# Gather semaphores by tile parity, and a wait for tile k-2, in a relational graph layer

## The chip, the cores and the metric

The kernel runs on one core of one Trainium2 chip. The metric is the device time of one execution in microseconds (us). Before the change it is 2786.23 us, the median of three runs (2786.18 to 2788.09).

## The reference

The layer takes 6250 nodes with 128 features each and 200000 edges (a source, a destination and one of 16 relations each). Cut to what matters, with `src`, `dst`, `rel` per edge:

```
h      = relu(layernorm(x))
dots   = sum((h[src] @ tokeys.T) * relations[rel] * (h[src] @ toqueries.T)) / 128
values = exp(dots);  values = values / (sum of values over edges of the same (src, rel))
output[rel, src] += values * h[dst]          # segment sum over the edges
weights = einsum('rb,bij->rij', comps, bases_w)
out     = x + relu(sum over r of weights[r] @ output[r])
```

## The kernel before

The work has two stages. In the **first stage** the nodes are taken in 49 blocks of 128, and the edges in 50 chunks. For each block TensorE multiplies the normalised rows with all 16 relation weights and SyncE stores the products as a table `Z_messages` in device memory: row `node*16 + relation`, 128 floats, and one last row of zeros. Beside it the edges are sorted into 49 buckets by source block. GpSimd scatters a window of records per chunk with an indirect DMA (`scatter`, L354). Each scatter waits until the one before has landed (L352), and then GpSimd's sequencer raises the counter `pool_go` (L353) before the DMA. A last scatter (L376) writes end marks, which are the number of the zero row.

Then a few small VectorE instructions (L566 to L576, each waiting for the one before, on the semaphore `nt`) work out for each bucket how many tiles of 128 edges it has: at least 32 (`FLOOR`), at most 36 (`G`). TensorE turns these into one row `ROWI`: the number of tiles of each bucket, and two running totals of 16 per tile, one over even buckets and one over odd ones.

In the **second stage** the 49 buckets are worked through in order. For bucket b:

- VectorE works out the row numbers of its edges (`IDX`, L622). The unused places of a bucket's last tiles hold the number of the zero row.
- GpSimd, in `gather` (L388), loads the number of tiles, waits for `IDX` and until the buffer is free (bucket b-2 was added up), raises `pool_go`, and issues one indirect DMA per tile (`tile`, L396 to L398). Each brings 128 rows of `Z_messages`, 64 KB, into `Gbuf[b % 2]`, and adds 16 to a semaphore when it has landed. Before the change this is `gat[b % 2]`: one semaphore for even buckets and one for odd ones. Tiles 0 to 31 are always issued, tiles 32 to 35 behind nested comparisons (L401). Between two gathers of a bucket there is no wait.
- TensorE, VectorE and ScalarE meanwhile build one-hot matrices and weights of the bucket (`tables`, `sum_counts`, `lookups`, `weighted_onehot`).
- TensorE, in `aggregate` (L1086), waits until all gathers of the bucket have landed and adds them up in 36 matrix products (L1093). It does this one step late: in step b it aggregates bucket b-1. VectorE's `finish` (L679) adds x and SyncE stores the block (L283).

Each engine runs its own program, in the order in which it is written, and they meet only at semaphores. GpSimd's program of the second stage holds nothing but these gathers, in a loop of two buckets per turn. A sequencer reads the program and hands instructions to the engine. In the trace, instructions of the sequencer carry a q (POOLq).

Of the kernel before, what the change touches and what calls it, by code (L numbers as in the profile page):

```python
# [32 lines left out]
def program(nc, x, src, dst, rel, tokeys, toqueries, relations, comps, bases_w, out):  # L33
# [8 lines left out]
    NB = -(-N // P)  # L42
# [7 lines left out]
    G = 36  # L50
    BCAP = G * P
    STRIDE = 2 * BCAP
    FLOOR = 32
# [8 lines left out]
    with ExitStack() as ctx:  # L62
        def sb(name, shape, dt):
            return ctx.enter_context(nc.sbuf_tensor(name, shape, dt))

        def sem(name):
            return ctx.enter_context(nc.semaphore(name))
# [92 lines left out]
        NT = sb("NT", [NB, 6], F32)  # L160
        NTI = sb("NTI", [NB, 2], I32)
        ROWI = sb("ROWI", [1, 3 * NB + 1], I32)
        upto16 = sb("upto16", [NB, NB], F32)
        PARI = sb("PARI", [NB, 2], I32)
# [35 lines left out]
        s = {n: sem("s_" + n) for n in names}  # L200
        zst = [s["zst0"], s["zst1"]]
        rl = [s["rl0"], s["rl1"]]
        gat = [s["gat0"], s["gat1"]]
# [29 lines left out]
        def dyn(i):  # L233
            return not isinstance(i, int)
# [73 lines left out]
        def _(pool):  # L308
# [78 lines left out]
            with pool.If(bad < 1):  # L387
                def gather(b, par):  # L388
                    n = pool.value_load(ROWI[0:1, bass.ds(b, 1)], min_val=FLOOR, max_val=G)  # L389
                    pool.wait_ge(s["idx"], b + 1)  # L390
                    if dyn(b) or b >= 2:
                        pool.wait_ge(s["acc"], b - 1)

                    pool.sem_inc(s["pool_go"], 1)

                    def tile(k):  # L396
                        g.indirect_dma_start(Gbuf[par][:, k, :], None, Z, bass.IndirectOffsetOnAxis(IDX[par][:, k:k + 1], 0))\  # L397
                            .then_inc(gat[par], 16)  # L398

                    def tail(k):  # L400
                        with pool.If(n > k):  # L401
                            tile(k)
                            if k + 1 < G:
                                tail(k + 1)

                    for k in range(FLOOR):
                        tile(k)
                    tail(FLOOR)

                for p in range(2):  # L410
                    g.memset(Gbuf[p], 0.0).then_inc(s["marks_sb"], 1)
                pool.wait_ge(s["marks_sb"], 3)
                gather(0, 0)
                gather(1, 1)
                with pool.Fori(1, (NB - 1) // 2) as j:
                    gather(j * 2, 0)
                    gather(j * 2 + 1, 1)
                gather(NB - 1, 0)
# [10 lines left out]
        def _(dve):  # L429
            v = nc.vector  # L430
            cnt = {}

            def chain(ins, name):

                cnt[name] = cnt.get(name, 0) + 1
                ins.then_inc(s[name], 1)
                dve.wait_ge(s[name], cnt[name])
# [129 lines left out]
            chain(v.tensor_scalar(NTI[:, 0:1], NT[:, 0:1], float(P - 1), None, ALU.add), "nt")  # L567
            chain(v.tensor_scalar(NTI[:, 1:2], NTI[:, 0:1], 7, None, ALU.logical_shift_right), "nt")
            chain(v.tensor_scalar(NT[:, 1:2], NTI[:, 1:2], float(FLOOR), None, ALU.max), "nt")
            chain(v.tensor_scalar(PARI[:, 1:2], PARI[:, 0:1], 1, None, ALU.bitwise_and), "nt")  # L570
            chain(v.tensor_tensor(NT[:, 3:4], NT[:, 1:2], PARI[:, 1:2], ALU.mult), "nt")
            chain(v.tensor_tensor(NT[:, 2:3], NT[:, 1:2], NT[:, 3:4], ALU.subtract), "nt")

            chain(v.tensor_scalar(NT[:, 4:5], MX[:], float(WIN), None, ALU.is_gt), "nt")
# [343 lines left out]
        def _(pe):  # L918
# [101 lines left out]
            pe.wait_ge(s["rec_sb"], NCH)  # L1020
            pe.wait_ge(s["v"], NCH)

            pe.wait_ge(s["nt"], 10)
            t_.matmul(bank[3][0:1, 0:NB], NT[:, 1:2], identf[0:NB, 0:NB], start=True, stop=True)
            for p in range(2):
                t_.matmul(bank[3][0:1, (1 + p) * NB:(2 + p) * NB], NT[:, 2 + p:3 + p], upto16[:], start=True, stop=True)
# [5 lines left out]
            with pe.If(bad < 1):  # L1032
                def turn_records(b, par, rl_total):
                    pe.wait_ge(rl[par], rl_total)
                    if dyn(b) or b >= 1:
                        pe.wait_ge(s["ri"], b)
                    if dyn(b) or b >= 2:

                        pe.wait_ge(s["w"], b * 10 - 10)
                    pe.sem_inc(s["pe_go"], 1)  # L1040
                    t_.transpose(bank[3][:, 0:G], RL[par][:], identf[0:G, 0:G]).then_inc(s["rl_t"], 1)

                def tables(b, par):
                    pe.wait_ge(s["ohn"], b + 1)
                    pe.wait_ge(s["ohr"], b + 1)
                    if dyn(b) or b >= 1:
                        pe.wait_ge(s["ow"], b * 9)
                    for k in range(9):
                        n = min(8, G - k // 2 * 8)
                        mm = t_.matmul(bank[k % 2][0:n * R, :],  # L1050
                                       OHR[par][:, k // 2 * 8:k // 2 * 8 + n, :].rearrange("p k r -> p (k r)"),
                                       OHN[par][:, 4 * k:4 * k + 4, :].rearrange("p k n -> p (k n)"),
                                       start=(k < 2), stop=True, skip_group_check=True)
                    mm.then_inc(s["cnt"], 1)

                    if dyn(b) or b >= 1:
                        pe.wait_ge(s["oht"], b * 3)
                    pe.wait_ge(s["ord"], b + 1)
                    for k in range(G // 2):
                        mm = t_.transpose(bank[TPB[k // 8]][:, :].bitcast(BF16)[:, k % 8 * P:(k % 8 + 1) * P],  # L1060
                                          ORD[:, 2 * k:2 * k + 2, :, :].rearrange("p k x r -> p (k x r)"), identb[:])
                    mm.then_inc(s["tp"], 1)

                def sum_counts(b):
                    pe.wait_ge(s["v"], NCH)
                    pe.wait_ge(s["cx"], b + 1)
                    if dyn(b) or b + 1 < NB:

                        pe.wait_ge(s["ri"], b + 2)
                    pe.wait_ge(s["vr"], b + 1)  # L1070
                    t_.matmul(VT, VR[:].rearrange("p t r -> p (t r)"), identf[:], start=True, stop=True)
                    t_.matmul(CNT, RS[:].rearrange("p t r -> p (t r)"), CX[:], start=True, stop=True).then_inc(s["cs"], 1)

                def lookups(b):
                    pe.wait_ge(s["oht"], b * 3 + 3)
                    pe.wait_ge(s["bd"], b * 2 + 2)
                    for k in range(5):
                        if k >= 2:
                            pe.wait_ge(s["ow"], b * 9 + 2 * k - 2)
                        for m in range(4 if k < 4 else 2):  # L1080
                            mm = t_.matmul(bank[LKB[k % 2][m // 2]][:, m % 2 * 2 * P:(m % 2 + 1) * 2 * P], ORT[:, 4 * k + m, :],  # L1081
                                           BD[:].rearrange("p t n -> p (t n)"), start=(m % 2 == 0), stop=True,
                                           skip_group_check=True)
                        mm.then_inc(s["lk"], 1)

                def aggregate(b, par):  # L1086
                    g_total = pe.value_load(ROWI[0:1, bass.ds(b + (1 + par) * NB, 1)], min_val=16 * FLOOR, max_val=16 * G * (NB + 1) // 2)
                    pe.wait_ge(s["ow"], b * 9 + 9)
                    pe.wait_ge(gat[par], g_total)
                    if dyn(b) or b >= 1:  # L1090
                        pe.wait_ge(s["o"], b)
                    for k in range(G):
                        mm = t_.matmul(bank[2][:, 0:EMB], OW[:, k, :], Gbuf[par][:, k, :],  # L1093
                                       start=(k == 0), stop=(k == G - 1))
                    mm.then_inc(s["acc"], 1)

                def stepb(b, par, rl_total):
                    if dyn(b) or b + 1 < NB:
                        turn_records(b + 1, 1 - par, rl_total)
                    if dyn(b) or b < NB:  # L1100
                        tables(b, par)
                        sum_counts(b)
                    if dyn(b) or b >= 1:
                        aggregate(b - 1, 1 - par)
                    if dyn(b) or b < NB:
                        lookups(b)

                turn_records(0, 0, 16)
                stepb(0, 0, 16)
                stepb(1, 1, 32)  # L1110
                with pe.Fori(1, (NB - 1) // 2) as j:
                    stepb(j * 2, 0, j * 16 + 16)
                    stepb(j * 2 + 1, 1, j * 16 + 32)
                stepb(NB - 1, 0, 0)
                stepb(NB, 1, 0)
# [49 lines left out]
```

## Time and profile before

| | |
|---|---|
| time, median of 3 | 2786.23 us |
| time of the profiled execution | 2787.04 us |
| span of the profiled execution, first to last instruction | 2785.3 us |
| first gather starts | 777.34 us |
| last gather starts | 2765.66 us |
| gathers | 1593, in 49 buckets |
| GpSimd busy | 1733.6 us, 62% of the span |
| TensorE (matrix products) busy | 1644.4 us, 59% |
| VectorE busy | 1647.4 us, 59% |
| ScalarE busy | 473.1 us, 17% |

PE is TensorE's products, PEld its weight loads, DVE is VectorE, ACT ScalarE, POOL GpSimd, SP SyncE. A gather's record covers the time in which GpSimd makes its descriptors. The data land later. "Idle before, releaser" says how long an engine stood idle before an instruction and what ended that; "issue" is time in which it waited for nothing that the profile shows. Times are counted from the first instruction.

### The profile page before, as it was taken

The page shows a single profiled execution, that of the slowest core. Times are in us where ns is not written, and L with a number is a line of the kernel's source. Part 1 is how long each engine was busy: PE and PEld are TensorE (multiplying, and loading weights), DVE is VectorE, ACT ScalarE, POOL GpSimd, SP SyncE. Part 2 cuts the span into 40 slices and gives each one's busy share as a digit, 9 for nine tenths or more (in the row PEclk, how much of TensorE's full clock was granted, in tenths as well). Part 3 has the DMA queues.
Part 4 walks back from the last instruction along what each step waited for, and adds up shares of the span by engine and source line. Part 5 has one row for each costly group of instructions (what it writes and reads, how often), then busy time and mean ns, then how long its engine had stood idle before and what let it go on. Part 6 is the DMA issues. An engine that isn't in the chain of part 4 may idle for free.

```text
span 2785.3 us, 29351 instructions
## 1 busy us (share of the span) xinstructions
PE 1644.4 (59%) x8960; PEld 1219.2 (44%) x9010; DVE 1647.4 (59%) x2412; ACT 473.1 (17%) x897; POOL 1733.6 (62%) x1730
## 2 busy tenths in 40 slices
PE   1999999999744554454455435444543544454353
PEld 1666666666523333343334324333432433343243
DVE  5999999999665544544554454445445445544540
ACT  1333333333211101100110110011011001101100
POOL 1133333333367777777777777777777777777775
PEclk9788888888766666666666666666666766666666
DMA  3111112211112222222222222222222222222222
GB/s 98 77 77 77 77 77 83 85 79 77 58 46 54 55 55 54 55 55 55 54 54 55 54 55 55 54 54 55 55 53 55 55 55 53 55 55 54 54 55 42
DMA packets 71663, 169.01 MB, mean 61 GB/s; under 512 B 29075, under 2 KB 37468, under 8 KB 65217
## 3 DMA queue, kind: packets, MB, share of 16 engines
q0 software_dynamic: 52704, 106.67, 15.4%
q1 hardware_dynamic: 18940, 62.10, 6.0%
q8 instruction: 9, 0.15, 0.0%
q14 instruction: 10, 0.08, 0.0%
HBM read 112.09 MB, written 56.56 MB: 61 GB/s over the span
## 4 chain that ended last, share of the span: by engine, by line
POOL 53%; PE 24%; issue 18%; DVE 2%; DMA 2%; POOLq 1%; ACT 0%; SPq 0%; DVEq 0%; ACTq 0%
POOL arena L397 53%; PE bank L975 10%; PE bank L990 8%; PE bank L954 1%; PE bank L955 1%; DMA stage<-in_edge_type 1%; PE bank L982 1%; PE bank L983 1%; POOLq L389 1%; PE bank L1002 1%; PE bank L1003 0%; PE bank L1093 0%; DVE stats L467 0%; DMA bucket_streams<-arena,IDXW 0%; DVE SC L491 0%
## 5 line engine op out<-in xcount | busy, mean ns | idle before, releaser
L397 POOL DMA_INDIRECT arena<-Z_messages,IDX x1593 | 1504.1, 944 | 495.7 <-issue 485.1
L1093 PE MATMUL bank<-arena 128*128 128x128 f32 x3528 | 513.6, 319 | 759.2 <-DMA arena<-Z_messages,IDX 759.2
L1093 PEld LDWEIGHTS bank<-arena 128*128 128x128 f32 x3528 | 505.7, 234 | 769.5 <-issue 769.5
L679 DVE SCALAR_TENSOR_TENSOR O<-bank,X 128x128 f32<-128x128 f32 x49 | 14.3, 291 | 733.9 <-PE bank L1093 733.9
L354 POOL DMA_INDIRECT bucket_streams<-REC,IDXW x50 | 71.9, 1438 | 463.8 <-ACT REC L843 423.4
L899 ACT COPY pay_all<-bank 128x1024 bf16<-128x1024 bf16 x147 | 108.0, 807 | 1372.8 <-PE bank L1060 1346.1
L975 PE MATMUL bank<-pay_all,stage 125*128 125x98 f16 x1600 | 296.1, 359 | 0.6 <-ACT PFS L823 0.5
L671 DVE TENSOR_TENSOR arena<-stage,bank 128x512 f32<-128x512 bf16 x441 | 267.8, 679 | 0.3 <-PE bank L1081 0.2
L975 PEld LDWEIGHTS bank<-pay_all,stage 125*128 125x128 f16 x1600 | 236.7, 149 | 51.0 <-issue 0.8
L615 DVE TENSOR_TENSOR stage<-bank,NLF 128x4608 bf16<-128x4608 f32 x49 | 242.4, 4947 | 0.0
L990 PE MATMUL bank<-WT,HT 128*128 128x512 f32 x392 | 236.5, 757 | 0.0
L1050 PE MATMUL bank<-stage,OHR 128*128 128x512 bf16 (+1 forms) x392 | 180.7, 623 | 69.2 <-DVE arena L671 62.6
L1081 PE MATMUL bank<-pay_all 128*128 128x256 bf16 x882 | 135.8, 283 | 114.7 <-DVE arena L671 109.8
L630 DVE TENSOR_TENSOR pay_all<-bank,T 128x512 f32<-128x512 f32 x98 | 63.1, 686 | 198.8 <-PE bank L1050 198.8
L362 POOL TENSOR_TENSOR PR<-SO 128x128 f32<-128x128 f32 x49 | 133.4, 2723 | 71.9 <-ACT SO L830 70.5
L491 DVE TENSOR_TENSOR_SCAN SC<-restart,OHB 125x1568 f16<-125x1568 f16 x50 | 171.4, 3428 | 5.6
L890 ACT COPY ORD<-OHR 128x2304 bf16<-128x2304 bf16 x49 | 103.5, 2111 | 377.4 <-DVE OHR L613 377.4
L1081 PEld LDWEIGHTS bank<-pay_all 128*128 128x128 bf16 x882 | 75.1, 99 | 163.0 <-DVE arena L671 151.3
L990 PEld LDWEIGHTS bank<-WT,HT 128*128 128x128 f32 x392 | 92.5, 261 | 113.4 <-ACT stage L855 59.9
L525 DVE TENSOR_REDUCE RK<-M 125x32 f16<-125x1568 f16 x50 | 140.0, 2800 | 1.7
L855 ACT COPY stage<-bank 128x512 f32<-128x512 f32 x196 | 114.9, 586 | 121.9 <-PE bank L990 121.9
L1050 PEld LDWEIGHTS bank<-stage,OHR 128*128 128x128 bf16 (+1 forms) x441 | 56.0, 137 | 176.0 <-issue 119.7
(164 smaller groups left out, 1718.0 us busy)
## 6 DMA issues: line engine op xcount, KB each, us to landing
Z_messages<-stage SPq DMA_DIRECT2D x48, 1024.0 KB, 3.9
arena<-Z_messages,IDX POOLq DMA_INDIRECT x1593
out<-O SPq DMA_DIRECT2D x48, 64.0 KB
arena<-in_L_gnn_bases_w SPq DMA_DIRECT2D x1, 1024.0 KB, 23.6
RL<-bucket_streams SPq DMA_DIRECT2D x49, 18.0 KB
Z_messages<-stage SPq DMA_DIRECT2D x1, 848.0 KB
bucket_streams<-REC,IDXW POOLq DMA_INDIRECT x50, 3.0
stage<-in_src SPq DMA_DIRECT2D x1, 781.2 KB
```

The lines of the kernel that those rows point to most:

```text
L362: g.tensor_tensor(PR[par][:], SO[:, 0:P], SO[:, P:2 * P], ALU.mult).then_inc(s["prod"], 1)
L397: g.indirect_dma_start(Gbuf[par][:, k, :], None, Z, bass.IndirectOffsetOnAxis(IDX[par][:, k:k + 1], 0))\
L491: v.tensor_tensor_scan(SC[par][:].rearrange("p b t -> p (b t)"), restart[:].rearrange("p b t -> p (b t)"), OHB[par][:].rearrange("p b t -> ...
L525: v.tensor_reduce(RK16[:], M[:].rearrange("p b t -> p t b"), AX.X, ALU.add).then_inc(s["m_sum"], 1)
L615: v.tensor_tensor(OHN[par], over_b(iotaP, G), over_t(NLF[:], P), ALU.is_equal)\
L671: v.tensor_tensor(OW[:, n:n + 4, :], OHN[par][:, n:n + 4, :], bank[LKB[k % 2][h]][:, :].rearrange("p (t n) -> p t n", t=4), ALU.mult)\
L855: a.copy(ZS[par][:, k * 512:(k + 1) * 512], bank[4 + k % 2][:, :]).then_inc(s["z_sb"], 1)
L975: mm = t_.matmul(bank[2][:, 0:2 * NB], OHS[par][:, :, t], PAY[par][:, :, :, t].rearrange("p x b -> p (x b)"), start=(t == 0), stop=(t == T ...
L990: t_.matmul(bank[4 + k % 2][:, :], HT[par][:], WT[:, 4 * k:4 * k + 4, :].rearrange("p r i -> p (r i)"), start=True, stop=True).then_inc(s[ ...
L1050: mm = t_.matmul(bank[k % 2][0:n * R, :], OHR[par][:, k // 2 * 8:k // 2 * 8 + n, :].rearrange("p k r -> p (k r)"), OHN[par][:, 4 * k:4 * k ...
L1081: mm = t_.matmul(bank[LKB[k % 2][m // 2]][:, m % 2 * 2 * P:(m % 2 + 1) * 2 * P], ORT[:, 4 * k + m, :], BD[:].rearrange("p t n -> p (t n)") ...
L1093: mm = t_.matmul(bank[2][:, 0:EMB], OW[:, k, :], Gbuf[par][:, k, :], start=(k == 0), stop=(k == G - 1))
```

## The change

The two semaphores `gat` change their meaning: they count tiles with an even and with an odd number inside their bucket, over all buckets, not buckets with an even and an odd number. Each gather of tile k first waits until tile k-2 of the same bucket has landed. Tiles 0 and 1 of a bucket wait until all even, or all odd, tiles of the earlier buckets have. Where the total comes from a register (all buckets but the first) a step of `pool_go` stands between the wait and the gather, and GpSimd loads two more numbers from `ROWI` per bucket. `aggregate` waits for both totals. The totals are worked out anew, with one more VectorE instruction in the chain on `nt`.

```diff
@@ gather, on GpSimd
                     n = pool.value_load(ROWI[0:1, bass.ds(b, 1)], min_val=FLOOR, max_val=G)
+                    landed = None
+                    if dyn(b) or b >= 1:
+                        landed = [pool.value_load(ROWI[0:1, bass.ds(b - 1 + (1 + q) * NB, 1)], min_val=16 * FLOOR // 2,
+                                                  max_val=16 * G // 2 * NB) for q in range(2)]
                     pool.wait_ge(s["idx"], b + 1)
...
                     def tile(k):
+
+                        if landed is not None:
+                            pool.wait_ge(gat[k % 2], landed[k % 2] + 16 * (k // 2) if k >= 2 else landed[k % 2])
+                            pool.sem_inc(s["pool_go"], 1)
+                        elif k >= 2:
+                            pool.wait_ge(gat[k % 2], 16 * (k // 2))
                         g.indirect_dma_start(Gbuf[par][:, k, :], None, Z, bass.IndirectOffsetOnAxis(IDX[par][:, k:k + 1], 0))\
-                            .then_inc(gat[par], 16)
+                            .then_inc(gat[k % 2], 16)
@@ totals, on VectorE
-            chain(v.tensor_scalar(PARI[:, 1:2], PARI[:, 0:1], 1, None, ALU.bitwise_and), "nt")
-            chain(v.tensor_tensor(NT[:, 3:4], NT[:, 1:2], PARI[:, 1:2], ALU.mult), "nt")
+            chain(v.tensor_copy(NTI[:, 0:1], NT[:, 1:2]), "nt")
+            chain(v.tensor_scalar(PARI[:, 1:2], NTI[:, 0:1], 1, None, ALU.logical_shift_right), "nt")
+            chain(v.tensor_copy(NT[:, 3:4], PARI[:, 1:2]), "nt")
@@ TensorE
-            pe.wait_ge(s["nt"], 10)
+            pe.wait_ge(s["nt"], 11)
@@ aggregate, on TensorE
-                    g_total = pe.value_load(ROWI[0:1, bass.ds(b + (1 + par) * NB, 1)], min_val=16 * FLOOR, max_val=16 * G * (NB + 1) // 2)
+                    landed = [pe.value_load(ROWI[0:1, bass.ds(b + (1 + q) * NB, 1)], min_val=16 * FLOOR // 2,
+                                            max_val=16 * G // 2 * NB) for q in range(2)]
                     pe.wait_ge(s["ow"], b * 9 + 9)
-                    pe.wait_ge(gat[par], g_total)
+                    for q in range(2):
+                        pe.wait_ge(gat[q], landed[q])
```

## Rows read from the trace of the kernel before

**Rows 1.** The page, busy tenths of PE and POOL in 40 slices of 69.6 us.

```profile
PE   1999999999744554454455435444543544454353
POOL 1133333333367777777777777777777777777775
```

**Rows 2.** The page, the chain that ended last: shares by engine, then by line.

```profile
POOL 53%; PE 24%; issue 18%; DVE 2%; DMA 2%; POOLq 1%; ACT 0%; SPq 0%; DVEq 0%; ACTq 0%
POOL arena L397 53%; PE bank L975 10%; PE bank L990 8%; PE bank L954 1%; PE bank L955 1%; DMA stage<-in_edge_type 1%; PE bank L982 1%; PE bank L983 1%; POOLq L389 1%; PE bank L1002 1%; PE bank L1003 0%; PE bank L1093 0%; DVE stats L467 0%; DMA bucket_streams<-arena,IDXW 0%; DVE SC L491 0%
```

**Rows 3.** The page, groups: count | busy, mean ns | idle before, what ended it.

```profile
L397 POOL DMA_INDIRECT arena<-Z_messages,IDX x1593 | 1504.1, 944 | 495.7 <-issue 485.1
L1093 PE MATMUL bank<-arena 128*128 128x128 f32 x3528 | 513.6, 319 | 759.2 <-DMA arena<-Z_messages,IDX 759.2
```

**Rows 4.** Busy time of each engine in three stretches.

```profile
0.00:777.00 777.00, 689.87 (x3034) 473.97 (x3037) 684.56 (x707) 263.76 (x702) 229.51 (x137) 0.85 0.21 78
777.00:2765.00 1988.00, 943.90 (x5855) 734.75 (x5901) 962.51 (x1704) 209.31 (x195) 1502.84 (x1592) 0.67 0.22 55
2765.00:2786.00 21.00, 10.62 (x72) 10.46 (x72) 0.29 (x1) 0.00 (x0) 1.29 (x2) 0.73 0.23 13
```

**Rows 5.** Timeline mid-stage: start, us, engine, line, operation [idle before, releaser].

```profile
1504.23 0.94 POOL L397 DMA_INDIRECT arena<-Z_messages,IDX  x1 [0.30 <-issue]
1505.48 0.94 POOL L397 DMA_INDIRECT arena<-Z_messages,IDX  x1 [0.31 <-issue]
1506.73 0.94 POOL L397 DMA_INDIRECT arena<-Z_messages,IDX  x1 [0.30 <-issue]
1508.08 10.77 PE L1093 MATMUL bank<-arena 128*128 128x128 f32 x72 [14.75 <-DMA arena<-Z_messages,IDX]
```

**Rows 6.** Timeline at the end of the first bucket (33 tiles).

```profile
817.37 0.94 POOL L397 DMA_INDIRECT arena<-Z_messages,IDX  x1 [0.31 <-issue]
820.86 3.32 PE L1093 MATMUL bank<-arena 128*128 128x128 f32 x15 [11.23 <-DMA arena<-Z_messages,IDX]
```

**Rows 7.** Timeline at the end of the span.

```profile
2765.66 0.94 POOL L397 DMA_INDIRECT arena<-Z_messages,IDX  x1 [0.30 <-issue]
2771.33 10.62 PE L1093 MATMUL bank<-arena 128*128 128x128 f32 x72 [28.15 <-DMA arena<-Z_messages,IDX]
2781.99 0.29 DVE L679 SCALAR_TENSOR_TENSOR O<-bank,X 128x128 f32<-128x128 f32 x1 [37.46 <-PE bank L1093]
```

**Rows 8.** Chain of waits around two scatters and the marks: start, us, what.

```profile
749.65 2.18 DMA bucket_streams<-REC,IDXW
...
752.81 0.95 POOL bucket_streams L354
...
758.01 8.57 DMA bucket_streams<-arena,IDXW
766.58 0.02 issue
766.60 0.47 SPq L269
```

**Rows 9.** Chain of waits from the first IDX to the first gathers.

```profile
776.35 0.10 DVE IDX L622
776.45 0.03 issue
776.47 0.02 POOLq L394
776.49 0.85 issue
777.34 1.01 POOL arena L397
778.35 0.30 issue
778.65 0.96 POOL arena L397
```

**Rows 10.** Single lines of GpSimd's sequencer: count, ns min/median/max, first and last start.

```profile
L352 POOLq EVENT_SEMAPHORE  x5: 17/17/17, 107.7 to 751.9; - x5
L353 POOLq EVENT_SEMAPHORE  x50: 17/17/43, 103.2 to 751.9; - x50
L389 POOLq FUSED_REGOPS  x72: 42/147/158, 767.2 to 2712.3; - x72
L389 POOLq TENSOR_LOAD <-ROWI x49: 284/289/313, 766.8 to 2712.0; - x49
L394 POOLq EVENT_SEMAPHORE  x49: 17/17/43, 776.5 to 2712.6; - x49
L401 POOLq COMPARE_BRANCH  x74: 34/45/53, 802.1 to 2751.6; - x74
```

**Rows 11.** Timeline, the changed VectorE instruction and the copy to ROWI.

```profile
752.71 0.14 DVE L570 TENSOR_SCALAR PARI<-PARI 49x1 int32<-49x1 int32 x1
754.70 0.30 DVE L578 CAST ROWI<-bank 1x148 int32<-1x148 f32 x1 [0.93 <-PE bank L1027]
```

**Rows 12.** The page, DMA queue of GpSimd: packets, MB, share of 16 engines.

```profile
q0 software_dynamic: 52704, 106.67, 15.4%
```

## The prediction

> **What bounds the kernel now.** First the 40 slices of the page [rows 1]: up to the tenth, TensorE is at nine tenths; from the twelfth on it is at four to five and GpSimd stands evenly at seven. Then the chain that ended last [rows 2]: 53% of it is line L397, the gather, and most of its 18% of "issue" has the same source, as the groups show [rows 3]: 1593 gathers of 0.944 us, with 485.1 us of "issue" before them, 0.30 us each. So GpSimd puts out one gather per 1.25 us with nothing between them but a fixed step [rows 5], while TensorE waits 759.2 us for landings [rows 3]. In the second stage the engines other than GpSimd are busy at most 962.5 of 1988 us [rows 4]. Second stage = number of gathers x interval between gathers: 2765.66 - 777.34 = 1988.3 us for 1592 intervals, 1.249 us each [rows 7, 9]. Whatever lengthens the interval lengthens the kernel; whatever lengthens another engine's part of a bucket does not, until it passes 32.5 x 1.249 = 40.6 us.
>
> **What the change does to the interval.** Today gather k starts two intervals, 2.50 us, after gather k-2, whether that has landed or not. From now on it starts no sooner than
>
> landing of k-2 (L after its start) + restart of GpSimd after the landing (W).
>
> L. The trace has no row of a gather's landing, but TensorE's first product of a bucket starts when the last gather has landed. Gathers start on a grid of 1.249 us from 777.34, and the product at 1508.08 comes 1.35, 2.60 and 3.85 us after three of them [rows 5]. 1.35 is out, since even a small scatter needs 2.18 us to land [rows 8]; 2.60 belongs to the 584th gather, and 584 = 18 x 32 + 8 fits the end of a bucket. SyncE goes on 0.02 us after a landing [rows 8], TensorE perhaps 0.05 to 0.07 us, so L = 2.55, with bounds 2.50 and 2.60.
>
> W. Two places show GpSimd restarting with nothing in its queue. First gather: VectorE's IDX ends at 776.45, 0.03 us, the sequencer's step L394 0.02 us, then 0.85 us until the gather starts, 0.90 together [rows 9]. Scatter: this one already waits in today's kernel for the landing of the one before it. It starts at 749.65, lands 2.18 us later at 751.83, and the next starts at 752.81, 0.98 us after the landing [rows 8], with two sequencer steps, L352 and L353 [rows 10], where the new code needs one. The new wait with its `pool_go` step has the form of the first place, so W = 0.90, bounds 0.85 and 0.98. It is not zero because today's queue is the cover that hides it: the last comparison L401 is done at 2751.6 [rows 10], 11 gathers before the last one starts at 2765.66 [rows 7]. A sequencer that has to see a landing first can't run ahead.
>
> Here a page of the Trainium skill bears on L: "DMA: Bandwidth & Descriptors", section "Anatomy of one DMA — SWDGE (gpsimd) path", gives about 2.0 us and bytes at 436 GB/s for one such DMA, for 64 KB 2.15 us. The trace disagrees by 0.4 us (2.60 less the wake-up) and decides; with 2.15 the cycle below would be 3.05 us and the time an estimated 3285 us.
>
> Cycle: 2.55 + 0.90 = 3.45 us, in which two gathers start: the even one leads, the odd one follows 1.25 us later (GpSimd's own pace) and has its own cycle of the same length. The odd one needs no second restart on the path, since its sequencer steps lie while the even one runs. 1.73 us per gather instead of 1.249.
>
> **The sum.** A bucket of 32 tiles is 16 cycles. One of 33 is 17: its last tile is alone, because tile 0 of the next bucket is even too and waits for exactly this tile. 1593 = 49 x 32 + 25, which I take as 25 buckets with one tile more: 24 x 16 + 25 x 17 = 809 cycles. From the first gather's start to the last one's: 808 x 3.45 + 1.25 = 2788.9 us. In the first bucket the totals are constants and there is no `pool_go` step, at most 16 cycles; I count them alike.
>
> Slow tiles. A bucket's last tile reads the zero row many times, and then lands later: 3.49 us to the product in the first bucket [rows 6]. In a 33-tile bucket the next cycle waits for it. Between 0 and 0.9 us each; I take 0.6 (nearer to the row): 15 us. The last bucket's final tiles read only the zero row; today they pile up and the last one lands some 5.6 us after its start [rows 7]. Apart from each other they should land in 3 to 5 us: three cycles longer by 1.5 us, and 1.5 us less after the last start: +4.5 and -1.5.
>
> New distance from first to last start: 2788.9 + 15 + 4.5 = 2808 us; before 1988.3; +820. With -1.5 at the tail, +818.5 us.
>
> The rest costs nothing, with this cover. One more VectorE instruction on `nt`, 0.14 us and a wait [rows 11]: `ROWI` is written at 754.70, and SyncE goes on only at 766.60, when the marks have landed [rows 8]; 11 us of cover. Two more register loads per bucket on GpSimd: one load takes 0.29 + 0.15 us of L389 [rows 10], so with small steps some 1.1 us more. They lie between the last gather's hand-over and a landing over 2 us later; uncovered they would cost 48 x 1.1 = 53 us, half-covered about 14 to 25. TensorE's added load before `aggregate` (about 0.5 us) falls into its 759.2 us of waiting [rows 3], which grows. The aggregate's end, 10.62 us of products, an add and a store [rows 7], stays as it is. `Gbuf` is free in time: the products of bucket b-2 are over some 30 us before. GpSimd queues nothing but gathers behind the waiting one; for them wait TensorE, then `finish`, then SyncE's store: all shift by the same 16 to 17 us per bucket. DMA engines are no limit: GpSimd's queue takes 15.4% of them [rows 12].
>
> Profiled execution 2787.04 + 818.5 = 3605.5 us; the median of the runs before lies 0.8 us lower, so **3605 us**. Its own range: cycle from 2.50 + 0.85 = 3.35 (-81 us) to 2.60 + 0.98 = 3.58 (+105 us), and slow tiles and loads +-20: 3510 to 3730.
>
> **Rivals.**
> 1. The wait is served nearer to the engine: the gather is already handed over when the semaphore arrives, and only the fixed 0.30 us between two gathers [rows 9] remains after the landing. Cycle 2.55 + 0.02 + 0.30 = 2.87; 808 x 2.87 + 1.25 + 19.5 = 2340 us, +350, time about 3137 us. Against it: the step on `pool_go` stands between wait and gather, and both places with such a step show 0.85 us and more. It may hold in the first bucket (16 cycles, -9 us). Beside it stands "Perfetto Trace Analysis", section "DMA Instruction — SWDGE (GPSIMD)", of the Trainium skill: an instruction is decoded and pushed to a wait queue, and waits for its semaphores there. If this held for all gathers, the time would be that of this rival. Chance 0.12.
> 2. The lost lead exposes the sequencer's own work: all loads, branches and register steps at the head of a bucket come after the landing, about 0.3 + 3 x 0.5 = 1.8 us, and 0.2 us more per pair for the register steps ahead of each wait. 48 x 1.8 + 808 x 0.2 = 248 us more: 3850 us. For it: nothing in the rows shows how long the sequencer takes for one gather, because the queue was always full. Against it: the register steps of a tile need no landing and can be done before it. Chance 0.08.
> 3. Not slower: the wait is always met already. It decides where L + W is under two intervals, 2.50 us. Then the price is nought, and 3 us could come back at the end, where the piled-up tiles of the last bucket delay each other: 2784 to 2787 us. That needs a landing by 1.6 us after the start, or a landing queued behind others today that gets shorter with two in flight. Against it: the scatter, which flies alone, needs 2.18 + 0.98 = 3.16 us. The same time comes out if the totals were too low and the waits void; the arithmetic (n >> 1 odd tiles, the rest even, 16 each, summed up to b) gives the right ones. Chance 0.03.
>
> **How the numbers follow.** Forecast 0.74, rival 1 0.12, rival 2 0.08, rival 3 0.03, others 0.03 (a mixture of 1 and the forecast mostly). Range 3430 to 3740: it holds nearly all of the forecast's own range and some of the mixtures, and leaves out most of the three rivals. A change of under 0.2% (5.6 us) can't be told from none. Slower by more: 0.74 + 0.12 + 0.08 + 0.03 = 0.97; within it 0.02 and faster 0.01 share rival 3.
>
> **What would show it.** The idle time before L397 would no longer be 0.30 us of issue but in turn 0.30 and about 1.26 us (3.45 - 1.25 - 0.94), with a DMA landing as releaser; gathers at distances of 1.25 and 2.20 us; 1.73 us on average; L394-like steps of the sequencer before each gather. After a 33-tile bucket a gap of 3.45 us or more. The last comparison L401 would come a few us before the last gather, not 14. First gather at 777.3 as before. Wrong would be: alternate gaps under 0.9 us (rival 1), gaps even and both long (rival 2), or an unchanged grid (rival 3).

## The result, and the profile after

| | before | after |
|---|---|---|
| time, median | 2786.09 us (8 runs, 2785.03 to 2788.42) | 3561.35 us (8 runs, 3559.78 to 3562.67) |
| ratio | 1 | 1.2781 (95%: 1.2767 to 1.2795) |
| span of the profiled execution | 2785.3 us | 3559.1 us |
| first to last start of a gather | 1988.3 us | 3541.54 - 776.13 = 2765.4 us |

The forecast was 3605 us, range 3430 to 3740. The page of the changed kernel, groups (count | busy, mean ns | idle before, what ended it), answers to [rows 3]:

```profile
L407 POOL DMA_INDIRECT arena<-Z_messages,IDX x1593 | 1503.4, 944 | 1273.6 <-DMA arena<-Z_messages,IDX 883.1
L1106 PE MATMUL bank<-arena 128*128 128x128 f32 x3528 | 511.3, 318 | 1542.3 <-DMA arena<-Z_messages,IDX 1542.3
```

As many gathers, as busy as before; their idle time grew from 495.7 to 1273.6 us, by 777.9 us, where the time grew by 775.3 us. The landing of a gather now ends 883.1 us of it. In the chain that ended last GpSimd's 53% [rows 2] have become the DMA's:

```profile
DMA 54%; issue 20%; PE 19%; POOL 3%; POOLq 2%; DVE 1%; SPq 0%; ACT 0%; DVEq 0%; ACTq 0%
```

The cycle, in the chain of waits of the changed kernel, mid-stage (start, us, what). Nothing of this kind lay between two gathers before:

```profile
1500.72 2.52 DMA arena<-Z_messages,IDX
1503.24 0.02 issue
1503.26 0.02 POOLq L404
1503.28 0.54 issue
1503.82 0.03 POOLq L403
1503.85 0.18 issue
1504.04 2.51 DMA arena<-Z_messages,IDX
```

The gather that starts at 1500.72 has landed 2.52 us later. The sequencer's step L404 (`pool_go`, behind the wait) follows after 0.02 us. Then it needs 0.54 us before it does its next thing, the register step L403 of the next tile: this is the handing over of the gather. 0.22 us after that the gather starts. That is 0.80 us from landing to start (0.79 in the cycle before this one) and a cycle of 3.32 us.

Timeline over two ends of a bucket (start, us, engine, line, operation [idle before, releaser]): first one of 32 tiles, whose last three gathers start at 992.86, 994.11 and 996.17, then one of 33, whose last is at 1507.34. They answer to [rows 5]:

```profile
992.86 0.94 POOL L407 DMA_INDIRECT arena<-Z_messages,IDX  x1 [1.10 <-DMA arena<-Z_messages,IDX]
994.11 0.94 POOL L407 DMA_INDIRECT arena<-Z_messages,IDX  x1 [0.31 <-issue]
996.17 0.94 POOL L407 DMA_INDIRECT arena<-Z_messages,IDX  x1 [1.12 <-DMA arena<-Z_messages,IDX]
999.42 0.94 POOL L407 DMA_INDIRECT arena<-Z_messages,IDX  x1 [2.31 <-DMA arena<-Z_messages,IDX]
...
1504.04 0.94 POOL L407 DMA_INDIRECT arena<-Z_messages,IDX  x1 [1.12 <-DMA arena<-Z_messages,IDX]
1505.33 0.94 POOL L407 DMA_INDIRECT arena<-Z_messages,IDX  x1 [0.36 <-issue]
1507.34 0.95 POOL L407 DMA_INDIRECT arena<-Z_messages,IDX  x1 [1.06 <-DMA arena<-Z_messages,IDX]
1511.96 0.95 POOL L407 DMA_INDIRECT arena<-Z_messages,IDX  x1 [3.68 <-DMA arena<-Z_messages,IDX]
```

Distances go 1.25 and 2.06 us in turn, as forecast, and the gap behind the lone 33rd tile (1507.34) is 4.62 us. The gap of 3.25 us after 996.17 is charged to the landing, but the gather it would wait for, that of 994.11, landed near 996.6; this is the reading that needed an experiment.

One thing recurs that no step of the prediction has. For 14 of the gathers, the 114th and then one in 111 or 112, the hand-over takes 3.2 to 3.6 us instead of 0.54. In the chain of waits, one of them (the late gather starts at 1165.22):

```profile
1161.46 0.29 POOL arena L407
1161.75 3.26 issue
1165.01 0.03 POOLq L403
```

In the kernel before, the idle time between two gathers is never over 0.31 us: a queue that runs 11 gathers ahead hides such a hand-over, if there is one.

The end of the chain, answering to [rows 7]: from the last gather's start to TensorE's products are now 3.72 us, not 5.67, since the zero-row tiles no longer queue behind each other.

```profile
3541.54 3.48 DMA arena<-Z_messages,IDX
3545.02 0.24 issue
3545.26 10.49 PE bank L1106 x72
```

### The profile page after: what moved, and what is told of

Read it like the earlier page. It is cut to its first block, busy times and chain, and to the rows that moved or that the text cites. A ratio compares the mean times of both kernels' runs of the same rounds, so it can differ in the third digit from the quotient of the medians.

```text
span 3559.1 us, 32997 instructions
## 1 busy us (share of the span) xinstructions
PE 1636.4 (46%) x8960; PEld 1214.5 (34%) x9010; DVE 1647.3 (46%) x2413; ACT 473.1 (13%) x897; POOL 1733.3 (49%) x1730
## 4 chain that ended last, share of the span: by engine, by line
DMA 54%; issue 20%; PE 19%; POOL 3%; POOLq 2%; DVE 1%; SPq 0%; ACT 0%; DVEq 0%; ACTq 0%
DMA arena<-Z_messages,IDX 53%; PE bank L986 8%; PE bank L1001 6%; POOL arena L407 3%; PE bank L965 1%; PE bank L966 1%; DMA X<-in_x 1%; POOLq L403 1%; PE bank L993 1%; POOLq L392 1%; PE bank L994 1%; PE bank L1013 0%; POOLq L404 0%; PE bank L1014 0%; PE bank L1106 0%
## 5 line engine op out<-in xcount | busy, mean ns | idle before, releaser
L407 POOL DMA_INDIRECT arena<-Z_messages,IDX x1593 | 1503.4, 944 | 1273.6 <-DMA arena<-Z_messages,IDX 883.1
L539 DVE TENSOR_TENSOR stage<-iotaS,RK 125x4096 f16<-125x4096 f16 x50 | 114.6, 2292 | 1.7
```

## The experiments

The result above is from a first session on a chip. The experiments ran in three more, the second (1 to 4), the third (5, 6, 7 and 10) and the fourth (8 and 9), each with the kernel before beside it, which took 2787.15, 2786.20 and 2786.33 us in them. These three were on three different chips (the record numbers them 15, 11 and 6).

**1. The pace alone: 33 gathers in each bucket, no wait.** `fixed_nowait`, from the kernel before:

```diff
-                    n = pool.value_load(ROWI[0:1, bass.ds(b, 1)], min_val=FLOOR, max_val=G)
-                    for k in range(FLOOR):
+                    for k in range(33):
                         tile(k)
-                    tail(FLOOR)
...
-                    g_total = pe.value_load(ROWI[0:1, bass.ds(b + (1 + par) * NB, 1)], ...)
+                    g_total = b * 264 + (528 - 264 * par)
```

> The kernel before, but every bucket issues 33 gathers (enough for this graph, whose buckets need 32 or 33), so that no count is loaded on GpSimd; no wait between gathers. The control of the three that follow. Theory (GpSimd's pace sets the stage): 1617 gathers at 1.249 us, 1616 x 1.249 = 2018.4 us from first to last start against 1988.3, so 2786 + 30 = 2816 us, between 2812 and 2822. If the loads at the head of a bucket had cost anything in the kernel before, it would be under that.

Measured: 2816.29 us, ratio 1.0108 (1.0091 to 1.0125); 2018.3 us from first to last start. As forecast: without waits the stage is the number of gathers times 1.249 us, and the loads at a bucket's head are free.

**2. One more in flight.** `fixed_d3`, from the changed kernel (in excerpt; the loads at a bucket's head are left out, as in 1):

```diff
+                        if dyn(b) or b >= 1:
+                            pool.wait_ge(gat[k % 3], b * 176 + 16 * (k // 3))
+                            pool.sem_inc(s["pool_go"], 1)
+                        elif k >= 3:
+                            pool.wait_ge(gat[k % 3], 16 * (k // 3))
...
-                            .then_inc(gat[k % 2], 16)
+                            .then_inc(gat[k % 3], 16)
-                    for k in range(FLOOR):
+                    for k in range(33):
```

> 33 gathers per bucket, three semaphores by k mod 3, and the gather of tile k waits until tile k-3 has landed, with the same register total and pool_go step as the change. Theory A (the interval is the larger of GpSimd's own 1.249 us and the cycle of landing and restart, 2.53 + 0.79 = 3.32 us, divided by the gathers in flight): 3.32 / 3 = 1.11 is under 1.249, so the grid is that of the control but for a little at each bucket's head, where tile 2 waits for the slow last tile: 2820 to 2865 us. Rival C (a semaphore step before a gather makes GpSimd start from rest each time, 0.94 busy + 0.79 = 1.73 us per gather whatever the depth, which the change's 1.737 us also fits): 776 + 1617 x 1.73 + 18 = 3590 us.

Measured: 2878.57 us, ratio 1.0332 (1.0315 to 1.0350), against 1.0108 of the control. Rival C falls, by some 700 us: with the same wait and the same step ahead of each gather, 1.249 us come back as soon as the budget is three intervals, but for the places below. The rival had to be tested, since 0.94 + 0.79 = 1.73 us fits the changed kernel's mean distance by chance. Theory A's range was missed by 14 us. Timeline of `fixed_d3` at a bucket's head (the bucket's first gather starts at 1501.84):

```profile
1500.59 0.95 POOL L403 DMA_INDIRECT arena<-Z_messages,IDX  x1 [0.30 <-DMA arena<-Z_messages,IDX]
1501.84 0.94 POOL L403 DMA_INDIRECT arena<-Z_messages,IDX  x1 [0.30 <-issue]
1503.09 0.94 POOL L403 DMA_INDIRECT arena<-Z_messages,IDX  x1 [0.30 <-issue]
1504.93 0.94 POOL L403 DMA_INDIRECT arena<-Z_messages,IDX  x1 [0.91 <-DMA arena<-Z_messages,IDX]
```

Tile 2 waits for the slow last tile of the bucket before: 1.84 us instead of 1.25, on the mean of all buckets 1.78, which is 48 x 0.53 = 25 us of the 62. Another 29 us are 13 starts that come 2.2 us late although the gather three before has landed in time. They are gathers with the rare long hand-over, 3.23 us here, every 111 gathers. One of them in the timeline:

```profile
1493.38 0.94 POOL L403 DMA_INDIRECT arena<-Z_messages,IDX  x1 [0.30 <-DMA arena<-Z_messages,IDX]
1496.85 0.94 POOL L403 DMA_INDIRECT arena<-Z_messages,IDX  x1 [2.52 <-issue]
```

The 7 us left fit single slow landings, of over 2.96 us (3.75 - 0.79).

**3. The change without loads.** `fixed_d2`, as 2 with two semaphores and tile k-2 (`b * 272` or `b * 256`, plus `16 * (k // 2)`).

> 33 gathers per bucket, two semaphores by parity and the wait for tile k-2, as the change has it, without the three loads at the head of a bucket. Theory A: 16 cycles of 3.34 us and one over the bucket's end, where the lone 33rd tile reads mostly the zero row, lands after some 3.3 us and is waited for, 4.1 us; 57.5 us per bucket, 3600 us in all, 3570 to 3630. Rival D (the buckets' ends cost nothing and the mean of 1.737 us holds for each gather without the loads less their part): under 3570.

Measured: 3617.49 us in one run. 53.42 us from a bucket's first to its last start, 4.23 us over its end, 57.65 together (57.5 expected), on the mean of all buckets. Theory A holds, D falls.

**4. Constant waits.** `static_wait`, as 3, written out for all buckets:

```diff
-                        if dyn(b) or b >= 1:
-                            pool.wait_ge(gat[k % 2], b * per + 16 * (k // 2))
-                            pool.sem_inc(s["pool_go"], 1)
-                        elif k >= 2:
-                            pool.wait_ge(gat[k % 2], 16 * (k // 2))
+                        if b * 33 + k >= 2:
+                            pool.wait_ge(gat[k % 2], 16 * ((17 - k % 2) * b + k // 2))
...
-                with pool.Fori(1, (NB - 1) // 2) as j:
-                    gather(j * 2, 0)
-                    gather(j * 2 + 1, 1)
+                for b in range(NB):
+                    gather(b, b % 2)
```

> As fixed_d2, but written out for all 49 buckets, so that each wait is against a constant and hangs on the gather itself, without a register step and without pool_go. Theory A (0.53 of the 0.79 us restart is the sequencer handing over a gather after its own step; a constant wait sits behind that, and 0.26 us remain, as in the first bucket of the changed kernel): cycle 2.55 + 0.26 = 2.81 us, about 49 us per bucket, 3200 us in all, 3150 to 3260. Rival B (the first bucket is quick for another reason, the restart from rest is 0.79 us in any form): as fixed_d2, about 3600 us.

Measured: 3169.03 us in one run, 448 us under `fixed_d2` in the same session. Its chain of waits:

```profile
1512.37 2.58 DMA arena<-Z_messages,IDX
1514.95 0.26 issue
1515.21 2.54 DMA arena<-Z_messages,IDX
1517.75 0.26 issue
1518.01 2.50 DMA arena<-Z_messages,IDX
```

0.26 us from landing to start, where the changed kernel has 0.79. Rival B falls, and the size of theory A holds: 0.53 us less in each cycle, 17 x 49 x 0.53 = 441 us. But `static_wait` leaves out two things at once, the number from a register and the step on `pool_go`. The trace of `fixed_d2` tells them apart. Its bucket 1 stands outside the loop, so that its waits are against constants too, but it has the step:

```profile
852.39 0.02 POOLq L400
852.41 0.75 issue
853.16 2.44 DMA arena<-Z_messages,IDX
```

The landing was at 852.37, so the restart is 0.79 us here as well, and the median cycle of this bucket is 3.32 us. In bucket 0 of the same trace, with constant waits and no step, it is 2.80 us. So it is the step between wait and gather that costs 0.53 us, not the register. A gather that carries its wait itself restarts 0.26 us after the landing; the reading is that it has been handed over by then, while one behind a step is handed over after it. By "Perfetto Trace Analysis", section "DMA Instruction — SWDGE (GPSIMD)", of the Trainium skill an instruction is pushed to a wait queue and waits there; this trace agrees for gathers with no step before them. Whether a register wait on the gather itself would do as well was not tried.

**5. One in flight.** `depth1`, from the changed kernel:

```diff
-                            pool.wait_ge(gat[k % 2], landed[k % 2] + 16 * (k // 2) if k >= 2 else landed[k % 2])
+                            if k == 0:
+                                pool.wait_ge(gat[0], landed[0])
+                            pool.wait_ge(gat[q], landed[q] + 16 * ((k - 1) // 2 + 1) if k >= 1 else landed[q])   # q = (k - 1) % 2
```

> The changed kernel with the wait one tile nearer: the gather of tile k waits until tile k-1 has landed (tile 0 until both totals of the earlier buckets have). Theory A: one gather per cycle of 2.53 + 0.79 = 3.32 us, 1592 x 3.32 = 5285 us, and some 40 us for slow last tiles; the head of a bucket hides under the landing, except about 0.6 us; 776 + 5325 + 19 = 6120 us, 6060 to 6200. Rival E (landing gets quicker with nothing else in flight, so that two in flight slow each other): under 5900.

Measured: 6029.19 us in one run, 31 under the range and far over rival E. The chain says why it is low:

```profile
1504.06 2.41 DMA arena<-Z_messages,IDX
1506.47 0.02 issue
1506.50 0.02 POOLq L407
1506.51 0.55 issue
1507.07 0.03 POOLq L406
1507.10 0.18 issue
1507.28 2.41 DMA arena<-Z_messages,IDX
```

The restart is as before, the landing takes 2.41 us where I counted 2.53. That can be the lone flight or the session; experiment 8 decides.

**6. Loads later.** `late_loads`, from the changed kernel (in excerpt): the even total is loaded at the head, the odd total between tiles 0 and 1, the number of tiles after tile 1.

```diff
-                    n = pool.value_load(ROWI[0:1, bass.ds(b, 1)], min_val=FLOOR, max_val=G)
...
-                        landed = [pool.value_load(... (1 + q) * NB ...) for q in range(2)]
+                        load(0)
...
                         if more:
+                            if k == 1:
+                                load(1)
                             pool.wait_ge(...)
...
-                    for k in range(FLOOR):
+                    for k in range(2):
+                        tile(k)
+                    n = pool.value_load(ROWI[0:1, bass.ds(b, 1)], min_val=FLOOR, max_val=G)
+                    for k in range(2, FLOOR):
```

> The changed kernel, with two of the three loads at a bucket's head put later: the odd total is loaded between tiles 0 and 1, the number of tiles between tiles 1 and 2. Theory F (in the changed kernel's trace the sequencer works 3.25 us from its step for tile 31 to its step for the next tile 0, 1.86 us of it three loads, while tile 30 has long landed; 24 bucket ends of 32 tiles pay for it, those of 33 wait for the lone tile instead): 24 x 1.26 = 30 us less, 3531 us, 3524 to 3540. Rival G (the sequencer has time for the loads, the gap at the ends is the slow last tile): unchanged, 3558 to 3564.

Measured: 3482.19 us, ratio 1.2496 (1.2477 to 1.2515), 79 us under the first session's changed kernel. Neither theory. The median cycle had become 3.26 us, which loads at a bucket's head can't do.

**7. A second step.** `fixed_d2_twogo`, as 3 with another `pool.sem_inc(s["pool_go"], 1)` before each gather.

> The kernel with 33 gathers per bucket and the wait for tile k-2, with a second step of pool_go between each wait and its gather. Theory A (the sequencer's steps after the wait lie in the cycle, one after the other, 0.06 us each as between the two steps before a scatter): cycle 3.31 + 0.06, 17 x 49 x 0.06 = 50 us more than 3617.5, 3655 to 3685. Rival H (a step is done beside the hand-over of the gather before and costs nothing): 3610 to 3625.

Measured: 3635.75 us in one run, 18 us over `fixed_d2` of another session, between the ranges of the two theories. Beside experiment 8's repetition of `fixed_d2` with an equal landing (3576.41 us) it is 59 us: theory A, with 0.07 us per cycle over 833 cycles. Both are single runs, in different sessions.

**8. The same kernels again, side by side.** `after_again` is the changed kernel unchanged, `late_loads_again` and `fixed_d2_again` those of 6 and 3.

> The changed kernel once more, beside its variants. Theory J (a gather's landing takes a different time on different chips: from its start to its last packet 2.198 us where the changed kernel was first timed, 2.17 where fixed_d2 was, 2.12 where late_loads was; the kernel before can't show it, since it waits for no single landing, and the changed one pays it in each cycle): the distance from first to last gather follows the landing of the chip at hand, 2765 us at 2.198 and some 810 us less per us of landing, so 2702 us and 3498 us in all at 2.12. Rival K (the time belongs to the kernel, and late_loads gained all its 79 us by its loads): 3558 to 3565 on any chip.

> The changed kernel with two loads put later, beside the changed kernel on one chip. Theory F: 24 bucket ends by 1.2 us and some more at the heads of the 33-tile buckets, 30 to 40 us less than the changed kernel beside it. Rival K: 79 us less.

> fixed_d2 once more, on the chip of the three kernels beside it. Theory J: its distance from first to last gather, 2820.8 us at a landing of 2.174 us, changes by some 830 us per us of landing: 2776 at 2.12. Rival K: 2821 again.

Measured: `after_again` 3506.23 us, ratio 1.2583 (1.2562 to 1.2604); `late_loads_again` 3483.69 us, ratio 1.2503 (1.2482 to 1.2524); `fixed_d2_again` 3576.41 us in one run. From first to last start: 2707.0, 2686.4 and 2780.8 us. From a gather's start to the start of its last packet, the median over the gathers of each trace:

| | session | start to last packet | first to last start |
|---|---|---|---|
| changed kernel | first | 2.198 us | 2765.4 us |
| changed kernel | fourth | 2.119 us | 2707.0 us |
| `fixed_d2` | second | 2.174 us | 2820.8 us |
| `fixed_d2` | fourth | 2.123 us | 2780.8 us |
| `late_loads` | third | 2.119 us | 2685.9 us |
| `late_loads` | fourth | 2.120 us | 2686.4 us |
| `depth1` | third | 2.119 us | 5234.9 us |

The chain of waits of the changed kernel in the fourth session; its restart is the 0.79 us of the first:

```profile
1501.31 2.42 DMA arena<-Z_messages,IDX
1503.74 0.02 issue
1503.76 0.02 POOLq L404
1503.78 0.54 issue
1504.32 0.03 POOLq L403
1504.35 0.18 issue
1504.53 2.40 DMA arena<-Z_messages,IDX
```

Theory J holds: identical code took 1.5% less where a landing took 0.08 us less, and the time of the kernel before showed nothing of it. Its landings have the session's value as well: 2.198 us in the first session, and 2.124 us for `floor27` in the third, where no gather waits for another. `depth1`'s lone flights took no less than the pairs of its session either: rival E falls altogether. Side by side, the later loads bring 22.5 us (3506.23 - 3483.69), 20.6 between the starts: theory F's place is right and its size somewhat high. From the starts of all gathers, a 32-tile bucket takes 53.07 instead of 54.07 us, a 33-tile one 56.71 instead of 56.59. What is saved at the end is partly given back behind it; it fits that tile 1 now starts 1.53 us after tile 0 on the mean, and 1.30 us in the changed kernel.

**9. Constant waits, three in flight.** `static_d3`, as 4 with `gat[k % 3]` and `16 * (11 * b + k // 3)`.

> As static_wait (33 gathers per bucket, written out, constant waits on the gather itself), with three semaphores by k mod 3 and the wait for tile k-3. Theory A (restart 0.26 us, cycle at most 2.8 us where a gather is only due 3.75 us later, and even the slow last tile, 3.5 us, is in time): the grid of fixed_nowait, 2816 to 2826 us; the 62 us that fixed_d3 took over it were its restart of 0.79 us after the slow tiles. Rival L (a wait on each gather costs something even when it is long met): 2840 to 2880 us.

Measured: 2833.46 us, ratio 1.0169 (1.0152 to 1.0186), between the two. Its group of the gather and, for comparison, those of `fixed_nowait` and of `fixed_d3` (count | busy, mean ns | idle before, what ended it):

```profile
L399 POOL DMA_INDIRECT arena<-Z_messages,IDX x1617 | 1528.5, 945 | 518.3 <-issue 491.1 <-DMA arena<-Z_messages,IDX 16.7 <-DVE IDX L620 10.4
```

```profile
L396 POOL DMA_INDIRECT arena<-Z_messages,IDX x1617 | 1526.8, 944 | 502.9 <-issue 492.5 <-DVE IDX L620 10.4
```

```profile
L403 POOL DMA_INDIRECT arena<-Z_messages,IDX x1617 | 1526.5, 944 | 565.6 <-issue 380.3 <-DMA arena<-Z_messages,IDX 174.9 <-DVE IDX L628 10.5
```

"issue" is no dearer with a wait on each gather (491.1 and 492.5 us), so rival L falls. Only 15 us of idle time are left over the control; with the restart behind a step it is 63 us (`fixed_d3`). Theory A had counted none. About half of the 15 us are 14 starts that come 0.4 to 1.4 us late, 8 us together, with no landing to explain them. They are the same gathers that have the long hand-over in `fixed_d3`, so it is most likely that again; without sequencer steps this trace can't show it. The rest are landings later than 3.75 - 0.26 = 3.5 us.

**10. A lower floor.** `floor27`, the kernel before with `FLOOR = 27`.

> The kernel before with FLOOR = 27, so that the last bucket (106 nodes) issues only the 27 gathers it needs; all others issue as many as before. Theory: five gathers of 1.249 us less, 6.2 us, and the last gather no longer lands behind four others that read only the zero row, some 2.5 us less from its start to the products: 2777.5 us, 2775 to 2780. Rival: another engine's work on the last bucket ends next and keeps the time within 0.2% of the kernel before.

Measured: 2775.27 us, ratio 0.9962 (0.9948 to 0.9975): 0.4% under the kernel before, clear of the noise. The trace has 1586 gathers, seven fewer, not five; the two others would be those of buckets that need only 31. 7 x 1.249 = 8.7 us, and TensorE's products now start 3.40 us after the last gather's start instead of 5.67 us [rows 7], 11.0 us together; 10.9 were measured:

```profile
2755.24 0.94 POOL L397 DMA_INDIRECT arena<-Z_messages,IDX  x1 [0.30 <-issue]
2758.64 10.87 PE L1093 MATMUL bank<-arena 128*128 128x128 f32 x72 [18.58 <-DMA arena<-Z_messages,IDX]
```

Not tried: the split of the semaphores without the waits. Gathers of two buckets in flight would then add to one semaphore, and TensorE's wait could be met by the wrong ones. Nor two tiles in one indirect DMA, which in this kernel has one row number per partition.

## Why the prediction was right

The mechanism was right: two intervals no longer cover landing plus restart, and the cycle paces the stage. The cycle was counted too long, and two smaller costs not at all. Against its own terms, in the first session (means from the starts of all gathers):

| term | forecast | measured |
|---|---|---|
| landing L | 2.55 us | 2.51 to 2.53 in the chain, 2.61 at times |
| restart W | 0.90 us | 0.79 us |
| cycle | 3.45 us | 3.32 in the chain, 3.37 on the mean inside a bucket |
| 32-tile bucket | 16 x 3.45 = 55.2 us | 15 x 3.37 + 4.73 = 55.2 us |
| 33-tile bucket | 17 x 3.45 + 0.6 = 59.3 us | 57.8 us |
| first bucket | 59.3 us | 49.7 us |
| last bucket, start to start | 57.5 us | 57.4 us |
| last start to products | 4.2 us | 3.7 us |
| first to last start | 2808 us | 2765.4 us |

**The bound** was read rightly: only distances between gathers counted, and VectorE's added instruction and TensorE's added load cost nothing. The first gather starts at 776.13 us.

**W was mis-sized** by 0.11 us. I took it from the very first gather [rows 9]. That one needs 0.85 us from the sequencer's step to the start again in the changed kernel (776.13); the later ones need 0.77 (0.75 behind the end of the step). The reading that it is not zero, because the queue's lead is the cover, was right, and experiment 4 splits it: 0.53 us that the step between wait and gather costs, 0.26 us the rest.

**The loads at a bucket's head** were put at nothing in the sum, with the note that they could cost 14 to 25 us half-covered. They are on the path in 32-tile buckets: there the next tile 0 waits for a tile long landed, and the sequencer's own row of steps sets the start. It is 4.73 us from tile 30 to the next tile 0, not 3.45. The extra 1.28 us hid the too long cycle in the sum of these buckets: 55.2 on both sides is two errors that cancel. Moving two of the three loads got 22.5 us back (experiments 6 and 8).

**The long hand-overs** were in no term. They are the difference between the 3.32 us of the chain and the mean of 3.37: in the 34 buckets between the first and the last that have none, the cycle inside a bucket is 3.33 us on the mean; in the 13 that have one it is 3.48 us, and such a bucket takes 2.3 to 2.8 us longer. 14 of them are some 35 us. Why they come every 111 or 112 gathers is open. The place in the program is not it: `fixed_d2` in a loop and `static_wait`, written out, have their late starts at the same gathers.

**How near the number came is in part luck.** 809 cycles of 0.13 us too much and the first bucket are some 112 us counted too much; the loads and the long hand-overs are some 65 us not counted. Their difference is the 43 us by which the distance was too long, within a few us.

**The lone 33rd tile** cost what was said: 3.90 us from its start to the next tile 0, where 3.45 + 0.6 = 4.05 were counted.

**The first bucket** followed rival 1, as the prediction allowed, and by about the 9 us it gave: 0.26 us restart, cycle 2.85 us on the mean. For all other buckets rival 1 was wrong for the reason given, the step between wait and gather.

**Rival 2** fell, but its idea was half right: register steps are done ahead of the landing, the loads of a head partly are not. **Rival 3** fell with L + W = 3.3 us against a budget of 2.50. Two slips in the working change nothing: with 2.15 us for the landing the time would be 3282 us and not 3285, and the forecast's own range begins at 3504 and not 3510.

**What no step had either** is that L is not a property of the kernel. In the fourth session the same code took 3506 us. The range covers both, but the sum's second decimals did not deserve their precision.

## What to carry to other kernels

A throttle of n transfers in flight is nearly free only while landing plus restart is under n times the issuing pace. Here 2.53 + 0.79 us stand against n x 1.249: two in flight made the kernel 28% slower, three 2.2% slower than the same gathers without waits. These 2.2% are the slow landings and the long hand-overs, for which the mean leaves too little room. Read the restart from a place where the queue is empty, since a queue that runs ahead shows neither it nor the landing. Keep sequencer steps from between the wait and the transfer where that is possible: the restart was then 0.26 us and not 0.79. A kernel that comes to wait on single landings inherits their time, with their slow ones and with what differs from one session to the next.

## What was unexpected of the hardware

- A gather's time from its start to its last packet was 2.198, 2.17, 2.12 and 2.12 us in four sessions, with kernels of one session within 0.01 us of each other. Whether this belongs to the chip or to where the table lies in memory stays open.
- The sequencer takes 0.54 us for one indirect DMA, between its step and its next instruction, and 3.26 us for one in about 112 of them. It shows only where the sequencer can't run ahead.
- A gather that reads nothing but the zero row landed after 3.48 to 3.77 us, against 2.5: the same 64 KB, all from one row.
